# A new order for the last groups of tokens: third group earlier, last x1 transposed at once, and mixing for the last tile too

**Trace summary.** The page is one execution under the profiler, slowest core; times in us unless marked ns, Lnnn a source line. Parts: engine busy times, 40 slices in busy tenths (PEclk is TensorE's granted clock), DMA queues, the critical chain, the costliest instruction groups (busy, mean ns, idle before and its releaser), DMA issues.

```text
span 182.6 us, 2608 instructions; the slowest of 8 cores (178.5 to 182.6 us)
## 1 busy us (share of the span) xinstructions
PE 141.2 (77%) x774; PEld 87.5 (48%) x774; DVE 133.0 (73%) x237; ACT 131.9 (72%) x297; POOL 124.1 (68%) x101
## 2 busy tenths in 40 slices
PE   6899978999562799593797558996797968679760
PEld 2337954567260356271445323662543754448640
DVE  5086298785549999659997746999998499663443
ACT  3434799985997768996679799467977196935942
POOL 0309434696879799999999999979979477400000
PEclk9999995559968559968589785799758796966785
DMA  5700759598877960096970004473000000000010
GB/s 46 232 1 4 175 93 230 136 197 209 200 166 197 231 137 0 7 155 154 230 185 2 0 5 101 80 130 56 0 0 4 0 16 13 0 5 28 15 31 14
DMA packets 10000, 15.91 MB, mean 87 GB/s; under 512 B 2561, under 2 KB 7297, under 8 KB 9986
## 3 DMA queue, kind: packets, MB, share of 16 engines
q1 hardware_dynamic: 9986, 15.75, 39.1%
HBM read 13.15 MB, written 2.59 MB: 86 GB/s over the span
## 4 chain that ended last, share of the span: by engine, by line
PE 23%; ACT 22%; DVE 18%; issue 15%; POOL 14%; DMA 6%; SPq 1%; DVEq 0%; POOLq 0%; ACTq 0%
DVE st L1216 9%; ACT dec L889 8%; POOL yc L1074 7%; POOL st L1053 5%; PE bank L614 3%; ACT L959 3%; DMA head<-in_head 3%; PE bank L641 2%; DMA bc_rep<-bc_rows 2%; DVE st L1199 2%; PE bank L633 2%; PE bank L610 2%; PE dec L646 2%; POOL duv L1085 1%; ACT L972 1%
## 5 line engine op out<-in xcount | busy, mean ns | idle before, releaser
L1216 DVE TENSOR_TENSOR_SCAN st<-dec,st 128x996 f32<-128x996 f32 (+2 forms) x40 | 73.8, 1858 | 13.8 <-ACT dec L889 13.6
L1074 POOL TENSOR_TENSOR yc<-st,bc_rep 128x992 f32<-128x992 f32 (+2 forms) x39 | 70.0, 1805 | 16.0 <-DVE st L1216 16.0
L889 ACT ACTIVATE dec<-dt_rep,head 128x248 f32<-128x248 f32 (+2 forms) x156 | 59.1, 421 | 7.6 <-DVE st L1216 7.4
L1053 POOL TENSOR_TENSOR st<-du_rep,bc_rep 128x992 f32<-128x992 f32 (+2 forms) x18 | 35.6, 1980 | 0.0
L596 PE MATMUL by_bank<-yc,mid 128*32 128x248 f32 (+2 forms) x320 | 26.2, 415 | 1.5 <-POOL yc L1074 1.5
L1199 DVE TENSOR_TENSOR st<-du_rep,by_bank 128x992 f32<-128x992 f32 (+2 forms) x18 | 18.1, 1005 | 3.8 <-DMA du_rep<-du_rows 2.1
L502 PE MATMUL bank<-ht,wcx 128*128 128x248 f32 (+1 forms) x64 | 15.2, 396 | 0.0
L898 ACT ACTIVATE rs<-mv,eps 128x2 f32<-128x2 f32 (+2 forms) x14 | 4.1, 292 | 14.7 <-DVE mv L1237 9.5
L596 PEld LDWEIGHTS by_bank<-yc,mid 128*32 128x32 f32 x320 | 7.8, 121 | 13.5 <-issue 7.8
L502 PEld LDWEIGHTS bank<-ht,wcx 128*128 128x128 f32 x64 | 12.5, 219 | 3.1 <-issue 1.6
L641 PE MATMUL bank<-xm,tail 128*128 128x256 f32 (+3 forms) x18 | 7.5, 534 | 3.7 <-ACT u L825 3.1
(11 more groups left out here) (168 smaller groups left out, 241.5 us busy)
## 6 DMA issues: line engine op xcount, KB each, us to landing
dt_rep<-dt_rows SPq DMA_DIRECT2D x24, 124.0 KB, 3.5
du_rep<-du_rows SPq DMA_DIRECT2D x24, 124.0 KB, 3.9
bc_rep<-bc_rows SPq DMA_DIRECT2D x12, 186.0 KB, 4.4
tail<-in_tail SPq DMA_DIRECT2D x1, 800.0 KB, 6.7
dt_rows<-dtv SPq DMA_DIRECT2D x6, 124.0 KB, 2.6
du_rows<-duv SPq DMA_DIRECT2D x6, 124.0 KB, 2.1
bc_rep<-bc_rows SPq DMA_DIRECT2D x4, 156.0 KB, 3.5
dt_rep<-dt_rows SPq DMA_DIRECT2D x8, 62.0 KB, 2.8
```

The lines of the kernel that those rows point to most:

```text
L889: last = activate(cols[:, j, 1:], times[:, j, :], ACT.Exp, scale=a_cols[:, J * k + j, n:n + 1])
L1053: tt(segments(s)[:, :, 1:], replicas(du_rep, c)[:, :, k, :], bc_of(c)[:, 0, n, :].unsqueeze(1).broadcast_to([P, J, CH[c]]), ALU.mult).then ...
L1074: tt(products_of(s), segments(s)[:, :, 1:], bc_of(c)[:, 1, n, :].unsqueeze(1).broadcast_to([P, J, CH[c]]), ALU.mult).then_inc(cmul_done, 1)
L1216: nc.vector.tensor_tensor_scan(states, dec[s % 2][:, 0:size], states, 0.0, ALU.mult, ALU.add).then_inc(scan_done, 1)
```

**Old kernel.**

| | before |
|---|---|
| median of 3 runs | 187.3 us (187.02 to 187.77) |
| the profiled execution's own time | 184.41 us |
| its span, slowest core | 182.6 us |
| busy: TensorE, VectorE, ScalarE, GpSimd | 77%, 73%, 72%, 68% |
| the last scan ends | 161.1 us |

**Task.**

```python
def attn(x):                                   # state-space block
    h = layernorm(x) * norm_w + norm_b
    x1, z = split(h @ in_proj_w.T)
    u = silu(causal_conv4(x1) + conv_b)
    dt, B, C = split(u @ x_proj_w.T)
    dt = softplus(dt @ dt_proj_w.T + dt_proj_b)
    state[t] = exp(dt * A) * state[t - 1] + (dt * u) * B     # 256 channels x 16 states
    y = sum(state * C) + u * D
    return (y * silu(z)) @ out_proj_w.T + residual

def ffn(x):                                    # nine paths, one chosen for each token
    m = mix0 * x[t - 1] + mix1 * x[t] + mix2 * x[t + 1]
    scores = tanh(m @ Wo1 + bo1) @ Wo2 + bo2
    p = argmax(scores)
    return layernorm(x + (m @ W1[p] + b1[p]) @ W2[p] + b2[p]) * gamma + beta

x1 = layernorm(x + attn(x))
out = layernorm(x1 + ffn(x1))
```

**Change tried.** The offsets of the third group (NEAR) get smaller from its first normalisation on. In LAST the first half of the output projection goes to half step 77, into a bank that the last products with B leave free; the last x1 is transposed at half step 85 and copied by VectorE instead of ScalarE; and the last tile is mixed by three products with diagonals and copied, as the other groups are, where before it multiplied x1 by three copies of W1 scaled with the mixing weights (w1m, made by GpSimd, now gone). The bias of the scores and the last part of the second product get half steps of their own (SCORES0, SECOND8). ScalarE's table for the last tanh is loaded at half step 82. The last norm of the first two groups is issued earlier.

```diff
-            STAT2=24, ROOT2=25, NORM2=26, ROOT3=37, NORM3=39, OUT3=38, X1T_ACT=6, MIX_ACT=9)
-NEAR = dict(X1B=10, GATE0=-6, GATE1=2, OUT0=2, OUT=3, STAT1=3, ROOT1=3, NORM1=7, X1T=4, MIX=10, HB=11, HA=12,
-            HA_ACT=13, SCORES=13, CHOOSE=13, CHOICE=14, CHOICE8=14, KEEP=17, DVE_KEEP=17, SECOND0=19, SECOND=19,
-            STAT2=23, ROOT2=25, NORM2=26, ROOT3=32, NORM3=27, OUT3=33, X1T_ACT=8, MIX_ACT=10)
-LAST = dict(X1B=9, GATE0=-7, GATE1=1, OUT0=2, OUT=2, STAT1=3, ROOT1=1, NORM1=6, X1T=14, TABLE=14, HB=15, HA=19,
-            HA_ACT=29, SCORES=17, CHOOSE=17, CHOICE=22, CHOICE8=29, KEEP=23, DVE_KEEP=19, SECOND0=15, SECOND=39,
-            STAT2=20, ROOT2=30, NORM2=26, ROOT3=36, NORM3=27, OUT3=26, X1T_ACT=6)
+            SECOND=20, SECOND8=20, STAT2=24, ROOT2=25, NORM2=26, ROOT3=29, NORM3=30, OUT3=32, X1T_COPY=6, MIX_ACT=9)
+NEAR = dict(X1B=8, GATE0=-6, GATE1=2, OUT0=2, OUT=3, STAT1=3, ROOT1=3, NORM1=5, X1T=4, MIX=7, HB=9, HA=10,
+            HA_ACT=11, SCORES0=11, SCORES=11, CHOOSE=12, CHOICE=12, CHOICE8=13, KEEP=13, DVE_KEEP=14, SECOND0=15,
+            SECOND=15, SECOND8=19, STAT2=24, ROOT2=25, NORM2=26, ROOT3=29, NORM3=29, OUT3=30, X1T_COPY=6, MIX_ACT=8)
+LAST = dict(X1B=9, GATE0=-7, GATE1=1, OUT0=-3, OUT=2, STAT1=3, ROOT1=1, NORM1=6, X1T=5, TABLE=2, MIX=7, HB=8,
+            HA=10, HA_ACT=12, SCORES0=4, SCORES=9, CHOOSE=9, CHOICE=11, CHOICE8=12, KEEP=12, DVE_KEEP=12, SECOND0=6,
+            SECOND=13, SECOND8=13, STAT2=14, ROOT2=14, NORM2=15, ROOT3=16, NORM3=17, OUT3=18, X1T_COPY=7, MIX_ACT=7)
...
+                elif b == 6:
+                    pe.wait_ge(dve_prod, dve_made(UNITS - 1))
                 elif b >= 2:
                     pe.wait_ge(scan_done, UNITS)
...
             def hidden_block(dst, c, cols):
-                if c < NC - 1:
-                    pe.wait_ge(*freed("mix", c))
-                    return mm(dst, w1[:, cols], mixed_of(c), start=True, stop=True)
-                pe.wait_ge(*freed("x1t", c))
-                pe.wait_ge(w1m_ready, 1)
-                a = FFN_TILES[c][0] * P
-                for i in range(3):
-                    last = mm(dst, w1m[:, i, cols], x1t[:, a + i:a + i + width(c)], start=i == 0, stop=i == 2)
-                return last
+                pe.wait_ge(*freed("mix", c))
+                return mm(dst, w1[:, cols], mixed_of(c), start=True, stop=True)
...
                 if q == past(last_group, "TABLE"):
-                    table("silu_and_others")
+                    table("exp_and_others")
...
-                    for i in range(3):
-                        last = ts(w1m[:, i, :], w1, mix[:, i:i + 1], None, ALU.mult)
-                    last.then_inc(w1m_ready, 1)
...
+            def copy_last_x1t():
+                c = NC - 1
+                a, b = OUT_TILES[c]
+                dve.wait_ge(*full("x1t", c))
+                dve.wait_ge(*full("mix", c - 1))
+                nc.vector.tensor_copy(x1t[:, 1 + P * a:1 + P * b], bank_of("x1t", c)[:, 0:P * (b - a)]
+                                      ).then_inc(free_sem("x1t", c), 1)
```

More of the change, by code:

```diff
@@ L59 @@
 PAST = dict(X1B=7, GATE0=-5, GATE1=2, OUT0=2, OUT=2, STAT1=5, ROOT1=5, NORM1=6, X1T=4, MIX=6, HB=11, HA=13,
-            HA_ACT=14, SCORES=13, CHOOSE=14, CHOICE=15, CHOICE8=16, KEEP=17, DVE_KEEP=18, SECOND0=20, SECOND=20,
-            STAT2=24, ROOT2=25, NORM2=26, ROOT3=37, NORM3=39, OUT3=38, X1T_ACT=6, MIX_ACT=9)
-NEAR = dict(X1B=10, GATE0=-6, GATE1=2, OUT0=2, OUT=3, STAT1=3, ROOT1=3, NORM1=7, X1T=4, MIX=10, HB=11, HA=12,
-            HA_ACT=13, SCORES=13, CHOOSE=13, CHOICE=14, CHOICE8=14, KEEP=17, DVE_KEEP=17, SECOND0=19, SECOND=19,
-            STAT2=23, ROOT2=25, NORM2=26, ROOT3=32, NORM3=27, OUT3=33, X1T_ACT=8, MIX_ACT=10)
-LAST = dict(X1B=9, GATE0=-7, GATE1=1, OUT0=2, OUT=2, STAT1=3, ROOT1=1, NORM1=6, X1T=14, TABLE=14, HB=15, HA=19,
-            HA_ACT=29, SCORES=17, CHOOSE=17, CHOICE=22, CHOICE8=29, KEEP=23, DVE_KEEP=19, SECOND0=15, SECOND=39,
-            STAT2=20, ROOT2=30, NORM2=26, ROOT3=36, NORM3=27, OUT3=26, X1T_ACT=6)
+            HA_ACT=14, SCORES0=13, SCORES=13, CHOOSE=14, CHOICE=15, CHOICE8=16, KEEP=17, DVE_KEEP=18, SECOND0=20,
+            SECOND=20, SECOND8=20, STAT2=24, ROOT2=25, NORM2=26, ROOT3=29, NORM3=30, OUT3=32, X1T_COPY=6, MIX_ACT=9)
[5 more added lines that the diff above has]
+            SECOND=13, SECOND8=13, STAT2=14, ROOT2=14, NORM2=15, ROOT3=16, NORM3=17, OUT3=18, X1T_COPY=7, MIX_ACT=7)
 FIRST_B = 4
@@ L74 @@
 STEPS = UNITS + 1 + max(*LAST.values(), max(NEAR.values()) - 2 * W) // 2
-LASTBANK = dict(out=6, HB=5, HA0=5, scores=2, choice=2, MA0=4, MB=2, Y=3)
+LASTBANK = dict(out=6, mix=4, HB=5, HA0=5, scores=2, choice=2, MA0=4, MB=2, Y=3)
 BANK = dict(transpose=1, x=0, dbl=1, dt=1, z=0, out=1, x1t=1, mix=1, HB=1, HA0=0, HA1=1, scores=1, choice=0, MA0=1,
@@ L113, in bank_orders @@
             jobs = [(name, "KEEP") for name, _ in parts(c, "MA")] + [("MB", "KEEP"), ("Y", "SECOND0"),
-                    ("choice", "CHOICE"), ("scores", "SCORES"), ("HB", "HB")] + [
-                    (name, "HA") for name, _ in parts(c, "HA")] + [("mix", "MIX")] * (c < NC - 1) + jobs
+                    ("choice", "CHOICE"), ("scores", "SCORES0"), ("HB", "HB")] + [
+                    (name, "HA") for name, _ in parts(c, "HA")] + [("mix", "MIX")] + jobs
         for i, (name, at) in enumerate(jobs):
@@ L236, in build @@
         x1b = sb("x1b", [P, TILES, DM])
-        w1m = sb("w1m", [P, 3, PATHS * PW + PW])
         hid = sb("hid", [P, 2, WIDE * P])
@@ L294, in build @@
         ident16_ready = sem("ident16_ready")
-        w1m_ready = sem("w1m_ready")
         nb_ready = sem("nb_ready")
@@ L659, in hidden, with scores_first @@
                     last.then_inc(full_sem(name, c), 1)
+            def scores_first(c):
+                bank = take("scores", c)
+                for i in range(width(c) // P):
+                    mm(bank[:, i * PATHS:(i + 1) * PATHS], ones[PW:PW + 1, :], bo2[PW:PW + 1, :], start=i == 0, stop=False)
             def scores(c):
-                bank = take("scores", c)
+                bank = bank_of("scores", c)
                 tiles = width(c) // P
-                for i in range(tiles):
-                    mm(bank[:, i * PATHS:(i + 1) * PATHS], ones[PW:PW + 1, :], bo2[PW:PW + 1, :], start=i == 0, stop=False)
                 pe.wait_ge(tanh_done, FFNS.index(c) + 1)
@@ L712, in second, with second_last @@
                             mm(cols[i], hid[:, k, i * P:(i + 1) * P], w2[:, k, :], start=False, stop=False)
+            def second_last(c):
+                bank = bank_of("Y", c)
+                a, b = FFN_TILES[c]
+                cols = [bank[:, i * DM:(i + 1) * DM] for i in range(b - a)]
                 pe.wait_ge(*freed("MB", c))
@@ L766, in _ @@
                             second(c)
+                        if q == past(c, "SECOND8"):
+                            second_last(c)
                         if q == past(c, "CHOICE"):
                             choice(c)
+                        if q == past(c, "SCORES0"):
+                            scores_first(c)
                         if q == past(c, "SCORES"):
@@ L774, in _ @@
                             hidden(c)
-                        if c < NC - 1 and q == past(c, "MIX"):
+                        if q == past(c, "MIX"):
                             mix_tokens(c)
@@ L1008, in _ @@
                             copy_choice_again(c)
-                        if c < NC - 1 and q == past(c, "MIX_ACT"):
+                        if q == past(c, "MIX_ACT"):
                             copy_mixed(c)
-                    if q == past(c, "X1T_ACT"):
+                    if c < NC - 1 and q == past(c, "X1T_COPY"):
                         copy_x1t(c)
@@ L1394, in _ @@
                         norm1(c)
+                    if c == NC - 1 and q == past(c, "X1T_COPY"):
+                        copy_last_x1t()
                     if q == past(c, "STAT1"):
```

**Predicted.** The prediction took no engine as full and one chain of hand-overs as the bound at the end; 2.0 - 1.3 - 2.0 - 0.4 - 1.8 + 0.7 = -2.8 us gave 184.5 us, range 182.6 to 186.6.

**After the run.** New time over old: 1.0356, so slower.

| | before | after |
|---|---|---|
| median | 187.17 us (4 runs, 187.02 to 187.77) | 190.97 us (4 runs, 190.67 to 191.83) |
| ratio to before | | 1.0356 (95% interval 1.0273 to 1.0439) |
| span, slowest core of the profiled execution | 182.6 us | 188.9 us |

The account below looks back on a forecast made before the run.

Parts of the forecast that it names:

- -4.8 us behind the last of them: After the last scan: shorter projection, transposition wait, mixing and choice, -1.3, -2.0, -0.4 and -1.8 us, against +0.7 us for a norm.
- The delay of the last scan: Last scan on VectorE: begins near 161.6 instead of 159.91 us behind the mask product; with ScalarE's shuffled decays, +2.0 us.
- The two gains between the last scan and the transposition: After the last scan: projection's first half done earlier, -1.3 us; transposition not waiting behind the third group's second products, -2.0 us.
- The projection's term: Output projection behind the last scan: 0.80 us of identity products and about 0.5 us of others leave the path, -1.3 us.
- Transposition to tanh: Last tile: mixing adds a product and copy, the 1.28 us table load leaves; 2.76 us become 2.4, -0.4 us.
- The choice behind tanh: Last tile: choice follows scores 0.9 us after tanh begins instead of 2.7, no longer behind third group's means, -1.8 us.
- The third group's second norm ahead of the last mask product: Behind the last scan: this norm now stands before the last product with the masks, +0.7 us.
- GpSimd's three copies of W1: GpSimd loses its products of W1 with the mixing weights; said to lie in no chain read, counted as nothing.
- The prediction's strongest rival: Mask chain holds the last scan 5 us or more, using up the gain behind it: 187.9 us; no chance of its own.

**Why the prediction was wrong.**

The forecast was 184.5 us, a gain of 2.8 us; the kernel took 190.97 us, 3.8 us more than before (187.17) by the medians and 3.6% more by the ratio (1.0356). The forecast counted +2.0 us for the scans on VectorE (numbered 0 to 39) and -4.8 us behind the last of them. From scan 28 to the end of the last scan the kernel lost 3.8 us in the median of the cores (6.4 us from the slowest core before to the slowest after), and behind the last scan it gained 0.1 us.

The main cause is work put ahead of the scans in queues that are served in order, in two pieces: the last normalisation of the first group of tokens and the mixing network of the third group. With the whole of both pieces put back and the last tile's new order kept, the kernel took 186.68 us beside 186.64 us of the kernel before (ratio 1.0125, interval 1.0007 to 1.0243), and from scan 28 to the last normalised tile 56.45 us beside 56.6 (60.6 with the whole change). With the third group alone put back it took 188.52 us (ratio 1.0225), with the first group's norm alone 189.42 us (1.0241). So the third group's earlier place costs 2.45 us (190.97 - 188.52) or 2.74 us (189.42 - 186.68), the first group's earlier last norm 1.55 us (190.97 - 189.42) or 1.84 us (188.52 - 186.68); the ratios give 1.2 to 1.3% and 1.0 to 1.2%. Single executions of the kernel before spread from 183.56 to 187.98 us in one series, so each of these differences is uncertain by a microsecond or more. What the ratio of 1.0125 leaves over stands in no stretch behind scan 28 of the profiled execution, and its cause is not shown.

- **The first group's last norm was not in the sum at all.** It looked like work that is off the path. Its negative means, of 2 elements a partition, came to stand ahead of the second group's choice and of scan 31 on VectorE, where they waited 0.77 us for ScalarE and ran 1.26 us. In all eight cores scan 28 to scan 32 took 15.4 us instead of 13.3. Moved alone in the kernel before, that norm made 188.22 us of 186.64.
- **The delay of the last scan, forecast at +2.0 us because the third group's product with the masks moved ahead of it, had the right sign but the wrong reason, and its size was luck.** Only the mask product was seen in front of the last scan. In the profile the stretch from scan 32 to the end of the last scan grew by 1.8 us in the median, but no core lost about 2 us: four lost 0.1 to 0.2 us and the others 3.4 to 4.4 us. With the first group's norm put back it was 28.85 us, against 24.3 with the third group back too: +4.5 us. No single hand-over makes it. With the last chunk's first gate (the product of y with silu(z)) moved behind scan 37 the 2.74 us that it had waited for sums were gone, and 1.86 us of waiting for a root on ScalarE, behind the mixing, stood there instead (core 2); with choice and mask product behind the scans as well the kernel still took 188.44 us, beside 185.46 us before, and the last two scans waited for ScalarE.
- **Which cores pay goes with TensorE's granted clock.** Over that stretch it was 0.86 on the four cores that lost 0.1 to 0.2 us, and 0.68 to 0.70 on the four that lost 3.4 to 4.4 us; there VectorE waited 2.8 to 3.4 us for the projection ahead of the third group's x1, against 1.2 us. With the first group's norm put back, seven cores took 28.8 to 29.0 us at 0.73 to 0.74, the eighth 25.9 us at 0.83. In the kernel before, cores at 0.73 took 23.5 us and cores at 0.84 to 0.86 took 23.1 to 23.9 us: there the lower clock went with no loss. No run changed the clock alone, so that it makes the split is argued and not shown.
- **The two gains between the last scan and the transposition, -1.3 and -2.0 us (first half of the projection earlier, transposition no longer behind the third group's second products), did not come.** The transposition waited 0.15 instead of 2.02 us behind its x1. But the third group's second products, which had stood ahead of the transposition, were moved ahead of the last sums, which the same chain needs: VectorE waited 3.38 us for these sums, before 1.26 us for the projection, and x1 was ready 6.78 us behind the last scan instead of 4.93. End of the last scan to transposition: 6.95 us before, 6.93 after. The step took a queue's work off one place without asking where it went. The projection's term was too large as well: with both pieces put back x1 was ready 4.51 us behind the last scan (median), 0.4 us sooner than before and not 1.3.
- **Transposition to tanh, forecast at -0.4 us, became +0.9 us**: 3.69 us (177.51 - 173.82) instead of 2.76 on the slowest cores, 3.4 us in the median. The mixing product of six passes took 1.62 us in a stretch whose granted clock was 0.50 of full speed, the lower of TensorE's two levels (1.2 of 2.4 GHz). With both pieces put back it took 0.91 us, and this step 2.61 us at a granted clock of 1.00: the size hangs on the clock.
- **The choice behind tanh, forecast at -1.8 us because it no longer stands behind the third group's means, was right**: from tanh to the last step of the choice it was 1.86 us instead of 3.51, -1.65 us, and the same median in every run that kept the last tile's new order.
- **The third group's second norm ahead of the last mask product was forecast at +0.7 us**; from the choice to the last normalised tile the time grew from 6.26 to 7.49 us, +1.2 us.
- **GpSimd's three copies of W1, scaled with the mixing weights and now gone,** were counted as nothing. The kernel with both pieces back, which lacks these 3.28 us of GpSimd work too, is no faster than the kernel before.
- **The prediction's strongest rival**, a last scan held 5 us or more by the third group's scores, choice and masks, came nearer, but it named that chain alone and not the first group's norm. By the forecast's own -4.8 us behind the last scan, 5 us would give 187.5 us and not 187.9.

The stretches add up: +2.0 +1.8 +0.4 -0.4 = +3.8 us from scan 28 on, beside +4.1 measured directly in the median of the cores. That the medians of the times differ by 3.8 us too is chance, as the time is that of the slowest core, where the same stretch grew by 7.0 us. What stays open is how the third group's 2.5 us divide among its single waits, since they replace one another, and how far the granted clock decides which cores pay them.

**What to carry to other kernels.**

On engines that serve their queues in order, "earlier" for one piece of work is "later" for all behind it: ask of each moved instruction what it will still be waiting for in its new place, and which item of the end's chain then stands behind it on that engine. A small instruction at the head of the queue of a chain that never rests can cost far more than the time it takes alone: the first group's means take 0.14 us where nothing is in their way, and cost about 2 us here. When work is taken out of one gap of a chain, look whether its new place is another gap of the same chain, and undo the pieces one at a time before touching single waits, as these replace one another.

**What the hardware showed that was not expected.**

A VectorE instruction of 2 elements a partition, the first group's means, took 1.26 us while GpSimd multiplied, and 0.14 us where no GpSimd product ran. In the kernel after it ends at 134.70 (133.44 + 1.26), and GpSimd's pair of products ends at 134.68 (130.51 + 4.17); on all eight cores it took 1.25 to 1.27 us and ended 0.02 us behind such a product. In the kernel before with that norm moved alone it was the same on all eight cores (1.24 to 1.27 us). With the norm and the third group put back it fell between two GpSimd products and took 0.13 to 0.14 us. The third group's means fit too: in the kernel after they began inside a GpSimd product, took 0.18 to 0.31 us and ended 0.02 us behind it on all eight cores; with both put back no such product ran, and they took 0.16 to 0.17 us. Both of its tensors, mv and rs, lie in SBUF. The Trainium skill, "SBUF — State Buffer", section "Who interferes with whom", says: "A DVE instruction with two SBUF inputs contends with a GpSimd instruction that reads SBUF", and of the pair of ports that the two share: "it's an exclusive lock". The trace agrees: the end of one is the end of the other to 0.02 us. That it is this port was not isolated by a run of its own.
